# Layer two's features with all values first, three staged quads ahead of the block boundary, and twelve scatters without pacing

## The chip, the cores and the metric

The kernel runs on one core of a Trainium2 chip. The metric is the device time of one execution in microseconds, the median of several runs. A second number is used beside it: the span of one profiled execution, from its first to its last instruction.

## What is computed

Four layers on 2500 nodes of 256 features and 80,000 edges, sorted by destination: a graph attention layer with 4 heads, a mixture of eight experts (top two), a second graph attention layer with 8 heads, and a last mixture of experts. The change lies in the second graph layer. Cut to what matters there:

```
Qh = (x @ Wq + bq).reshape(N, 8, 32)
Kh = (x @ Wk + bk).reshape(N, 8, 32)
Vh = (x @ Wv + bv).reshape(N, 8, 32)
s = einsum('nhc,nhc->nh', Qh, Kh) / sqrt(32)          # one score for a node and head
alpha = leaky_relu(s[src] + s[dst], 0.2)              # for an edge (and one loop for a node)
m = segment_max(alpha, dst); e = exp(alpha - m[dst]); denom = segment_sum(e, dst)
attn = segment_sum(Vh[src] * (e / denom[dst]), dst)   # the messages
```

x here is the layer-normalised output of the first mixture of experts. Products are made in two parts (a high and a low one), three matmuls for each product.

## The kernel before

Nodes stand in 20 tiles of 128 rows, and five blocks (NB) of four tiles (SUB). Synchronisation is written by hand: each engine runs its own list of instructions, in the order of the code, and semaphores join them.

**The features (end of routed_experts, L1385 on).** After the last tile of the experts, each block b goes through these steps. GpSimd gathers the experts' answers back (`gather_back`, L1541). VectorE adds them (`combine`, L2121 and L2126; for blocks 0 and 1 GpSimd does it) and takes the row statistics (`norm`). ScalarE normalises (`second_norm`, L1871). TensorE turns the rows (`turn_rows`, L1736, three banks in turn), ScalarE and VectorE split them into a high and a low part (`highs`, L160; `lows`, L165). TensorE then makes the values (`values`: four products, two banks in turn, each freed by VectorE, which adds the bias and keeps them, L2152), queries and keys (`queries_and_keys`: for each half f of the columns one query product, freed by ScalarE's `queries`, L1896, and one key product, freed by VectorE's `products`, L2160, which multiplies both), and the scores (`node_scores`, L1767, kept by `keep_scores`, L2165). In the kernel before, the queries have one bank and the keys another, and the hand-written order mixes the three: values of blocks 0 and 1, queries and keys of 0, then block by block values, queries and keys, and scores.

SyncE stores each block of values, with its column of ones, to a table in memory (L1608), then the normalised rows (L1610), then the scores (L1612, after the last score). GpSimd waits for all five stores of the table (`all_rows_out`) and then gathers rows of it by source node.

**Quads and staging.** The edges form 157 groups of 512. Two groups are a quad: eight gathers of 128 rows, each one instruction of GpSimd. In the message stage groups are read from a ring of eight quads. 32 quads of turns 1 to 8 are gathered early: GpSimd gathers each into one of four staging places (L935, four quads or 32 gathers are a round; L926 copies the indices of the next round behind the first quad of this one), and SyncE stores it to memory (L986, 1 MB), to be loaded into the ring later. `BEGUN` says how many quads of round 0 are gathered ahead of the boundary between the features' block and the block of the edges; in the kernel before it is 1.

**The block of the edges.** It starts behind the boundary, where SyncE clears semaphores (L136) and releases the others. `edge_scores` looks up the source scores of all edges: 80 items, each two passes of 12 matmuls on TensorE (L768) and two reductions on VectorE (L713); ScalarE loads pairs of ids (L662, 8 KB each) and TensorE spreads them (L756). Beside that GpSimd's list is: the rest of round 0, the scatters of the 20 tiles' destination scores (`place_scores`, L592) and one gather (L638), then rounds 1 to 7. Its waits are paced by `looked`, the count of look-up passes: before scatters 4, 8, 12 and 16 for one item more each; in rounds 1 to 5 for 14 items a round, from item 4 on; before round 6 for all picks. `edge_weights` makes the softmax's weights, mostly on VectorE. GpSimd's list goes on with the first eight quads of the ring (L893) and then the direct quads of the message stage, half of the quads of turns 1 to 8 and all later ones. A gather into the ring waits for the sums (L1374) of the quad whose place it takes. In `pass_messages` SyncE counts landed groups (L1280), VectorE multiplies them by the weights (L1355) and TensorE sums them (L1374), 176 steps.

The lines that the change touches and the prediction follows:

```
for a in range(NT):
    if a and a % 4 == 0:
        pool.wait_ge(looked, a // 4 * (paced * SUBS))
        pool.sem_inc(stage.quad_begun, 1)
    place_score(pool, line, s.first_edge, node, a, scattered)
...
stage.begun = BEGUN
all_rows_out(pool)
gather_ahead(pool, s, stage)
```

## Time and profile before

| | us |
|---|---|
| median of three runs | 2303.47 |
| lowest and highest of the three | 2297.96, 2310.57 |
| the profiled execution | 2296.5 |
| its span | 2294.8 |

| engine | busy us | share of the span |
|---|---|---|
| TensorE (PE) | 1597.4 | 70% |
| VectorE (DVE) | 1644.1 | 72% |
| ScalarE (ACT) | 834.9 | 36% |
| GpSimd (POOL) | 1451.8 | 63% |

Stages of layer two in the span: features to the boundary at about 1168.5 us, look-ups to 1404.3, weights to about 1541, messages to 2009, dense part and last layer to 2294.8. Times in a timeline are microseconds from the span's start. PE stands for TensorE's matmuls, PEld for its weight loads, SPq and the like for an engine's sequencer; "idle before" in brackets is the time that the engine stood still just before the instruction, and behind the arrow what ended it. PEclk is the granted TensorE clock, 1.00 for 2.4 GHz and 0.50 for 1.2 GHz.

### The profile page before, as it was taken

The numbers are of one execution on the slowest core, as the hardware profiler recorded it, in microseconds if no ns is written. First come the engines' busy times: TensorE is split into PE (matmuls) and PEld (weight loads), VectorE is DVE, ScalarE is ACT, GpSimd is POOL, SyncE is SP. The second block draws the span as 40 slices with busy tenths as digits, with TensorE's granted clock in tenths as the row PEclk, the third lists the DMA queues.
The fourth block names the chain that finished last, engine by engine and source line by source line (L and its number), as shares of the span: only waits on it lengthen the run. The fifth ranks groups of instructions, "written<-read, shape, count | busy, mean of one in ns | idle before, by whom it ended". The sixth has DMA issues, their size and how long they took to land. (4 is left out here: it accounts for less than half of the span.)

```text
span 2294.8 us, 38473 instructions
## 1 busy us (share of the span) xinstructions
PE 1597.4 (70%) x9905; PEld 1294.3 (56%) x9983; DVE 1644.1 (72%) x2687; ACT 834.9 (36%) x2138; POOL 1451.8 (63%) x1557
## 2 busy tenths in 40 slices
PE   5598136888756665397779995026788989749498
PEld 4477025566544444397667774024566666548387
DVE  6688834999754556777448889963688888586766
ACT  4365100000000002476223332043566777425554
POOL 4777777777777774628067777787777777600050
PEclk9699557999887777598879998567899999879799
DMA  5646644666433335245163667653666666330101
GB/s 163 219 131 219 210 142 144 217 205 207 125 106 106 106 107 157 102 159 157 57 193 108 201 215 255 208 182 108 199 208 214 215 208 198 102 93 1 47 10 36
DMA packets 132988, 346.47 MB, mean 151 GB/s; under 512 B 39881, under 2 KB 66521, under 8 KB 119347
## 3 DMA queue, kind: packets, MB, share of 16 engines
q0 software_dynamic: 66144, 180.94, 27.3%
q1 hardware_dynamic: 63407, 158.51, 19.6%
q10 hardware_dynamic: 3364, 6.16, 0.8%
q8 instruction: 31, 0.51, 0.1%
q14 instruction: 42, 0.34, 0.0%
HBM read 262.24 MB, written 83.28 MB: 151 GB/s over the span
## 5 line engine op out<-in xcount | busy, mean ns | idle before, releaser
L1355 DVE TENSOR_TENSOR ms_msg<-e_ring,ms_ps_w 128x1040 f32<-128x1040 f32 (+1 forms) x352 | 436.1, 1239 | 341.6 <-SPq L1280 338.1
L1374 PE MATMUL ms_ps_m<-ms_msg,ms_pick 128*128 128x260 f32 x1408 | 408.5, 448 | 196.5 <-DVE ms_msg L1355 113.1
L893 POOL DMA_INDIRECT e_ring<-table,e_index x465 | 440.2, 947 | 141.5 <-issue 137.2
L1374 PEld LDWEIGHTS ms_ps_m<-ms_msg,ms_pick 128*128 128x128 f32 x1408 | 303.9, 224 | 301.1 <-issue 247.2
L1374 PE MATMUL ms_ps_m<-ms_msg,all_xn 128*128 128x272 f32 x1408 | 378.9, 432 | 106.1 <-issue 80.8
L893 POOL DMA_INDIRECT e_ring<-table,l_index x369 | 350.4, 950 | 114.3 <-issue 109.9
L1374 PEld LDWEIGHTS ms_ps_m<-ms_msg,all_xn 128*128 128x128 f32 x1408 | 283.1, 208 | 201.7 <-issue 142.8
L935 POOL DMA_INDIRECT w_staged<-table,l_stage_index x256 | 266.3, 1040 | 86.6 <-issue 65.3
L768 PE MATMUL sc_ps_e<-sc_keys,sc_hot 125*128 125x100 bf16 (+1 forms) x3840 | 291.9, 230 | 21.3 <-DVE all_xn L713 18.4
L768 PEld LDWEIGHTS sc_ps_e<-sc_keys,sc_hot 125*128 125x128 bf16 x3840 | 256.2, 98 | 68.9 <-DVE all_xn L713 24.6
L670 ACT ACTIVATE sc_rows<-sc_ps_b 125x512 bf16<-125x512 f32 x320 | 173.1, 596 | 225.0 <-remote 99.8
L713 DVE TENSOR_REDUCE all_xn<-sc_ps_e 128x800 f32 (+1 forms) x240 | 235.8, 984 | 18.2 <-PE sc_ps_e L768 12.9
L1300 ACT ACTIVATE ms_ps_w<-all_xn 128x16 f32 x176 | 33.0, 187 | 562.8 <-DVE ms_msg L1355 562.2
L935 POOL DMA_INDIRECT e_ring<-table,e_stage_index x160 | 160.9, 1006 | 48.6 <-issue 44.2
L1350 DVE TENSOR_TENSOR all_acc<-all_acc,ms_ps_m 128x260 f32 (+1 forms) x352 | 148.4, 422 | 2.2 <-DVE all_acc L1350 1.3
L1341 DVE SCALAR_TENSOR_TENSOR ms_pick<-graph_dst_col,graph_tile_base,ms_ps_lane 128x512 f32<-128x512 f32 x176 | 130.2, 740 | 2.0 <-issue 1.5
L2696 POOL TENSOR_TENSOR all_xn<-all_xn,last_b 128x256 f32<-128x256 f32 x20 | 19.4, 1006 | 175.1 <-DVEq L2638 175.1
L1305 ACT ACTIVATE ms_gap<-graph_lane_row,ms_offset 128x128 f32<-128x128 f32 x352 | 119.8, 387 | 0.0
L756 PE MATMUL sc_ps_b<-sc_pair,sc_which 128*128 (+1 forms) x242 | 82.5, 401 | 46.0 <-DMA sc_pair<-src_pair 29.5
L708 DVE TENSOR_SCALAR sc_hot<-sc_rows,all_node_of 125x1024 bf16<-125x1024 bf16 x160 | 81.3, 509 | 35.6 <-PE sc_ps_e L768 30.9
L1313 ACT ACTIVATE all_xn<-ms_gap,ms_one 128x256 f32<-128x256 f32 x176 | 89.5, 508 | 0.0
L1341 DVE SCALAR_TENSOR_TENSOR all_xn<-graph_dst_col,graph_tile_base,ms_ps_lane 128x256 f32<-128x256 f32 x176 | 83.2, 473 | 0.3
(515 smaller groups left out, 2722.0 us busy)
## 6 DMA issues: line engine op xcount, KB each, us to landing
ahead<-w_staged SPq DMA_DIRECT2D x32, 1056.0 KB
e_ring<-ahead SPq DMA_DIRECT2D x32, 1056.0 KB
ahead<-e_ring SPq DMA_DIRECT2D x20, 1040.0 KB, 4.4
e_ring<-ahead SPq DMA_DIRECT2D x20, 1040.0 KB
e_ring<-table,e_index POOLq DMA_INDIRECT x465, 2.8
all_acc<-ahead SPq DMA_DIRECT2D x27, 256.0 KB, 3.3
ahead<-all_acc SPq DMA_DIRECT2D x27, 256.0 KB, 2.1
e_ring<-table,l_index POOLq DMA_INDIRECT x369, 2.8
```

What stands on the lines that cost most here:

```text
L670: act.activation(rows[0:KEYS, q, half * HALF:(half + 1) * HALF], ps_b[(2 * q + half) % 4][0:KEYS, :], ACT.Copy).then_inc(rows_kept, 1)
L713: dve.tensor_reduce(edge[:, bass.ds(it * ITEM + sub * SL, SL), :], found, AX.X, ALU.max).then_inc(picked, 1)
L756: pe.matmul(ps_b[(2 * i + half) % 4][:, :], which[:, :], b[:, i, half * HALF:(half + 1) * HALF], start=True, stop=True).then_inc(spread, 1)
L768: mm = pe.matmul(ps_e[lane][:, t * SLOT:t * SLOT + C], hot[0:KEYS, q % HOTS, cols], keys[0:KEYS, part, :, :].rearrange("p g h -> p (g h)") ...
L893: pool.indirect_dma_start(out=g.ring[:, slot * QUAD + i // GT, i % GT, :], out_offset=None, in_=s.table[:, :], in_offset=bass.IndirectOffs ...
L935: pool.indirect_dma_start(out=stage.rows[:, b, t, :], out_offset=None, in_=s.table[:, :], in_offset=bass.IndirectOffsetOnAxis(ap=stage.ind ...
L1305: wide = act.activation(gap[:, t - OURS, :], s.lane_row[:, :], ACT.Abs, bias=offset[:, t:t + 1])
L1313: act.activation(pick[:, b, OURS:GT, :], gap[:, :, :], ACT.Relu, scale=-1.0, bias=one[:, 0:1]).then_inc(late_pick_ready, 1)
L1341: dve.scalar_tensor_tensor(out=pick[:, b, 0:OURS, :], in0=s.dst_col[:, bass.ds(group * GT, GT)][:, 0:OURS].unsqueeze(2).broadcast_to([P, O ...
L1350: dve.tensor_tensor(into, into, ps_m[(q - LATE) % DEPTH][:, 0:W], ALU.add).then_inc(added, 1)
L1355: dve.tensor_tensor(msg[:, b, :, 0:R].rearrange("p t (h o) -> p t h o", h=H), ring[:, bass.ds(slot, 1), :, :].rearrange("p a t (h o) -> p ...
L1374: mm = pe.matmul(ps_m[b][:, 0:W], pick[:, b, t, :], msg[:, b, t, :], start=t == 0, stop=t == GT - 1)
```

## The change

It has four parts. BEGUN goes from 1 to 3, so that 24 gathers stand ahead of the boundary and 8 of round 0 behind it. Of the scatters, with 8 heads, the first wait for look-ups stands before scatter 16, for one item; those before 4, 8 and 12 are gone. (With 4 heads, in layer one, `unpaced` is 0 and nothing changes.) All three engines take the values of all five blocks first and queries, keys and scores after them, with VectorE's combine and norm of blocks 3 and 4 ahead of values 1 and 2. Queries and keys get two banks each: banks 6 and 7 for f = 0, banks 4 and 5, which the values use until then, for f = 1; a product waits for its bank's use one block ago, and the first use of banks 4 and 5 waits for the last value.

```diff
-            each, late, paced = (22, 8, 3) if H == 4 else (14, 10, 1)
+            each, late, paced, unpaced = (22, 8, 3, 0) if H == 4 else (14, 10, 1, 12)
...
                 for a in range(NT):
-                    if a and a % 4 == 0:
-                        pool.wait_ge(looked, a // 4 * (paced * SUBS))
+                    if a > unpaced and a % 4 == 0:
+                        pool.wait_ge(looked, (a - unpaced) // 4 * (paced * SUBS))
...
-    BEGUN = 1
+    BEGUN = 3
...
-        turn_banks, dot_bank, v_banks, q_bank, k_bank = banks[0:3], banks[3], banks[4:6], banks[6], banks[7]
+        turn_banks, dot_bank, v_banks = banks[0:3], banks[3], banks[4:6]
+        q_banks, k_banks = (banks[6], banks[4]), (banks[7], banks[5])
...
-                        for weights, bank, summed, freed in ((w_q, q_bank, q_sum, q_ready), (w_k, k_bank, k_sum, product_ready)):
-                            if b * KB + f >= 1:
-                                pe.wait_ge(freed, b * KB + f)
+                        for weights, bank, summed, freed in ((w_q, q_banks[f], q_sum, q_ready), (w_k, k_banks[f], k_sum, product_ready)):
+                            if b >= 1:
+                                pe.wait_ge(freed, b * KB + f - 1)
+                            elif f == 1:
+                                pe.wait_ge(v_ready, NT)
...
 TensorE
                 turn_rows(0)
                 turn_rows(1)
                 values(0)
+                turn_rows(2)
                 values(1)
+                values(2)
+                turn_rows(3)
+                turn_rows(4)
+                values(3)
+                values(4)
                 queries_and_keys(0)
-                turn_rows(2)
-                values(2)
-                queries_and_keys(1)
-                node_scores(0)
-                turn_rows(3)
-                values(3)
-                queries_and_keys(2)
-                node_scores(1)
-                turn_rows(4)
-                values(4)
-                queries_and_keys(3)
-                node_scores(2)
-                queries_and_keys(4)
-                node_scores(3)
-                node_scores(4)
+                for b in range(1, NB):
+                    queries_and_keys(b)
+                    node_scores(b - 1)
+                node_scores(NB - 1)
...
 ScalarE
                 highs(1)
-                queries(0)
                 highs(2)
-                queries(1)
                 second_norm(3)
+                second_norm(4)
                 highs(3)
-                second_norm(4)
-                queries(2)
                 highs(4)
-                queries(3)
-                queries(4)
+                for b in range(NB):
+                    queries(b)
...
 VectorE
                 values(0)
-                values(1)
-                products(0)
-                lows(2)
-                values(2)
                 combine(3)
                 norm(3)
-                products(1)
-                keep_scores(0)
+                lows(2)
+                values(1)
                 combine(4)
                 norm(4)
+                values(2)
                 lows(3)
+                lows(4)
                 values(3)
-                products(2)
-                keep_scores(1)
-                lows(4)
                 values(4)
-                products(3)
-                keep_scores(2)
-                products(4)
-                keep_scores(3)
-                keep_scores(4)
+                products(0)
+                for b in range(1, NB):
+                    products(b)
+                    keep_scores(b - 1)
+                keep_scores(NB - 1)
```

(`queries` and `products` read `q_banks[f]` and `k_banks[f]` in place of `q_bank` and `k_bank`.)

## Rows read from the trace of the kernel before

**Rows 1.** Table by stage: stretch, busy of PE, PEld, DVE, ACT, POOL, PEclk, DMA share, GB/s
```profile
1086.50:1149.20 62.70, 48.95 (x268) 43.59 (x268) 30.36 (x77) 15.18 (x29) 7.77 (x9) 0.84 0.21 67
...
1181.70:1404.30 222.60, 208.83 (x2034) 175.53 (x2070) 189.28 (x239) 83.82 (x154) 171.96 (x173) 0.99 0.58 188
1404.30:1541.00 136.70, 21.32 (x126) 17.55 (x126) 119.86 (x113) 32.01 (x37) 107.08 (x102) 0.59 0.62 201
1541.00:2009.00 468.00, 378.58 (x1408) 283.13 (x1408) 339.03 (x526) 287.53 (x1054) 349.72 (x384) 0.89 0.57 183
```

**Rows 2.** Waits, 1535 to 2010 us: who waited for whom, total, times, longest
```profile
DVE ms_msg L1355 <- SPq L1280: 127.1, 45, 8.1
...
POOL e_ring L893 <- issue: 109.9, 356, 2.4
...
POOL e_ring L893 <- PE ms_ps_m L1374: 3.0, 10, 0.3
```

**Rows 3.** GpSimd's timeline: start, duration, instruction, idle before and what ended it
```profile
1095.76 0.95 POOL L1541 DMA_INDIRECT all_acc<-ahead,moe_slot  x1 [0.30 <-issue]
...
1150.30 0.98 POOL L935 DMA_INDIRECT w_staged<-table,l_stage_index  x1 [0.80 <-POOL l_stage_index L926]
...
1159.09 0.94 POOL L935 DMA_INDIRECT w_staged<-table,l_stage_index  x1 [0.30 <-issue]
...
1168.98 2.42 POOL L935 DMA_INDIRECT w_staged<-table,l_stage_index  x1 [8.72 <-SPq L136]
...
1181.07 1.07 POOL L935 DMA_INDIRECT w_staged<-table,l_stage_index  x1 [0.93 <-PE sc_ps_e L783]
...
1201.56 1.01 POOL L592 DMA_INDIRECT line<-all_score,graph_first_edge  x1 [0.30 <-PE sc_ps_e L768]
...
1230.29 1.10 POOL L935 DMA_INDIRECT w_staged<-table,l_stage_index  x1 [0.30 <-issue]
...
1449.81 0.22 POOL L926 COPY l_stage_index<-graph_src_col 128x32 int32<-128x32 int32 x1
...
1507.36 8.57 POOL L935 DMA_INDIRECT w_staged<-table,l_stage_index  x1 [0.30 <-issue]
```

**Rows 4.** Waits, 1168 to 1405 us, of GpSimd's gathers for look-ups
```profile
POOL w_staged L935 <- PE sc_ps_e L768: 9.0, 30, 0.3
```

**Rows 5.** The gathers of the experts' answers (L1541): from issue to landing
```profile
DMA to landing us min/median/max: 3.0/3.8/4.1
```

**Rows 6.** VectorE's timeline in the features
```profile
1091.99 0.42 DVE L2152 TENSOR_TENSOR all_acc<-moe_bank,w_bias_rows 128x256 f32<-128x256 f32 x1 [0.29 <-PE moe_bank L174]
...
1101.58 1.29 DVE L165 TENSOR_TENSOR w_xt_low<-moe_bank,w_xt_high 128x512 fp32r<-128x512 f32 x2 [0.31 <-ACT w_xt_high L160]
...
1106.50 1.66 DVE L2121 SCALAR_TENSOR_TENSOR all_x<-all_xn,moe_top,all_x 128x256 f32<-128x256 f32 x4
...
1112.61 0.16 DVE L1951 SCALAR_TENSOR_TENSOR moe_shift<-moe_mean,moe_rstd 128x4 f32<-128x4 f32 x1
...
1127.85 0.42 DVE L2152 TENSOR_TENSOR all_acc<-moe_bank,w_bias_rows 128x256 f32<-128x256 f32 x1 [1.81 <-PE moe_bank L174]
1129.06 0.42 DVE L2152 TENSOR_TENSOR all_acc<-moe_bank,w_bias_rows 128x256 f32<-128x256 f32 x1 [0.79 <-PE moe_bank L174]
...
1145.58 0.42 DVE L2152 TENSOR_TENSOR all_acc<-moe_bank,w_bias_rows 128x256 f32<-128x256 f32 x1 [0.29 <-PE moe_bank L174]
1148.33 0.75 DVE L2160 SCALAR_TENSOR_TENSOR moe_qk<-moe_bank,w_bias_cols,moe_query 128x512 f32<-128x512 f32 x1 [2.32 <-PE moe_bank L174]
...
1155.61 0.75 DVE L2160 SCALAR_TENSOR_TENSOR moe_qk<-moe_bank,w_bias_cols,moe_query 128x512 f32<-128x512 f32 x1 [2.70 <-PE moe_bank L174]
1158.33 0.75 DVE L2160 SCALAR_TENSOR_TENSOR moe_qk<-moe_bank,w_bias_cols,moe_query 128x512 f32<-128x512 f32 x1 [1.97 <-PE moe_bank L174]
...
1162.94 0.19 DVE L2165 TENSOR_SCALAR all_score<-moe_bank 128x32 f32<-128x32 f32 x1 [2.74 <-PE moe_bank L1767]
```

**Rows 7.** The page's part on DMA issues: SyncE's stores of staged quads, layer one's
```profile
ahead<-e_ring SPq DMA_DIRECT2D x20, 1040.0 KB, 4.4
```

More of the change, by code:

```diff
@@ L1895, in queries @@
                             act.wait_ge(product_ready, (b - 2) * KB + f + 1)
-                        act.activation(query[:, b % 2, f, :], q_bank[:, :], ACT.Identity, bias=w.bias_cols[:, 0, f:f + 1]).then_inc(q_ready, 1)
+                        act.activation(query[:, b % 2, f, :], q_banks[f][:, :], ACT.Identity, bias=w.bias_cols[:, 0, f:f + 1]).then_inc(q_ready, 1)
                 def second_norm(b):
@@ L2159, in products @@
                             dve.wait_ge(dot_ready, b - 1)
-                        dve.scalar_tensor_tensor(out=qk[:, b % 2, f, :], in0=k_bank[:, :], scalar=w.bias_cols[:, 1, f:f + 1], in1=query[:, b % 2, f, :],
+                        dve.scalar_tensor_tensor(out=qk[:, b % 2, f, :], in0=k_banks[f][:, :], scalar=w.bias_cols[:, 1, f:f + 1], in1=query[:, b % 2, f, :],
                                                  op0=ALU.add, op1=ALU.mult).then_inc(product_ready, 1)
```

## The prediction

> **What bounds the kernel now.** I read the table by stage first: from 1541.0 to 2009.0 us (layer two's messages) no engine is over 81% busy, VectorE 339 of 468 us, GpSimd 350 [rows 1]. So some engine waits for another. The table of waits names it: VectorE's product waited 127.1 us in 45 places for SyncE's count of landed rows, while GpSimd, which issues the gathers, waited only for its own issue (356 gaps of 0.3 us) and never longer than 0.3 us for TensorE's sums to free a ring place [rows 2]. The gathers are GpSimd's one queue: about 1.25 us from start to start, for the seven steps from 1150.30 to 1159.09 make 8.79 us [rows 3]. Busy time reads 75% only because that 0.3 us stands between them. GpSimd's timeline shows the queue unbroken from the block boundary on: first gather after it at 1168.98, first score scatter at 1201.56, first gather of round 1 at 1230.29, round 6 at about 1439.8 (its index copy at 1449.81 stands behind eight gathers) [rows 3]. Its waits for the look-ups are 30 of 0.3 us, the ordinary gap: no pacing wait held it [rows 4]. So a microsecond taken from GpSimd's queue anywhere after the boundary is a microsecond off the end, until something else holds it; what follows from 2009 on starts when the messages end and is not touched. Before the boundary GpSimd idles: from its last row gather at 1095.76 to 1150.30 it waits for the table, which needs the last values, and then issues only 8 gathers [rows 3].
>
> **Part 1: sixteen gathers cross the boundary.** Before, the boundary is followed by 24 gathers, 1168.98 to 1201.56 = 32.6 us. After, 8 remain. The first is slow (2.42 us); the ninth of before starts at 1181.07, of which 0.63 us is a wait for the key matmuls (gap 0.93 against 0.30) that only the third quad had. So 11.5 us stay and the scatters start 21.1 us earlier after the boundary [rows 3]. The 16 gathers cost 20.0 us ahead of it and are free there if all 24 end before the scores do (part 2). Each quad also has its 1 MB store, and SyncE now finds three at once: 4.4 us each at worst by the like stores [rows 7], so ScalarE's first pair loads may come up to 8.8 us later, or not at all later, since one store was already in flight before them. I take 1 us: they are 8 KB each. Either way it costs the end nothing: the look-ups have 14 us of slack (part 3). The Trainium skill (DMA: Bandwidth & Descriptors, Queues, rings and completion order) says that a DMA engine goes round its queues packet by packet; by that the loads slip in between the stores and the delay is near zero, against 8.8 us by the bound above. The sum is the same by both.
>
> **Part 2: the new order of the features.** When do the last values end? VectorE sets it, for combine and norm of blocks 3 and 4 (6.3 us each, 1106.50 to 1112.77) now stand between the values. Chain: values(0) end at 1092.4; combine(3), norm(3) to 1098.7; lows(2) 1.3, to 1100.0; values(1), two of four products waiting and two to be made while VectorE watches, 2 to 3.7 us, to 1103.5; combine(4), norm(4) to 1109.8 (their rows were fetched by the gather of 1095.76, landing in at most 4.1 us [rows 5]: no wait); values(2) 3.6, to 1113.4; turning and splitting blocks 3 and 4, about 3.7, to 1117.1; values(3) and (4), eight steps of 0.73 to 1.2 us (the step between fresh products is 1.2 us at the low TensorE clock, as behind 1127.85), 5.9 to 9.6 us. So the last eviction starts at about 1122 (1119 to 1127), against 1145.58 [rows 6].
> Then come all queries, keys and scores. From the last eviction to the first product 2.75 us (1145.58 to 1148.33); block 1 follows without scores in 5.45 (twice the 2.72 between a block's two products, 1155.61 to 1158.33); blocks 2 to 4 take 7.28 each (1148.33 to 1155.61); the second product 2.72; to the last score 4.61 (1158.33 to 1162.94): 37.4 us. The last score comes at 1159.4 against 1162.94, so the boundary is **3.5 us earlier** (6.5 earlier to 1.5 later) [rows 6]. The second pair of banks is worth nothing in this sum: a block's two products already follow each other at 2.72 us, TensorE's pace, and evictions of 0.7 us fit in. What it covers is block 1 right behind block 0, at most 1 us.
> GpSimd: its first gather comes 4.7 us after the last eviction (1145.58 to 1150.30), so at 1126.7; 24 x 1.25 = 30 us, to 1156.7. The last score is at 1159.4 and the boundary some 5.5 us after: 8 us of cover. Gathers at 0.95 us beside the same products show that neither slows the other [rows 3, 6].
>
> **Part 3: who is late next.** Relative to the look-ups GpSimd is 21.1 us further on. Round 1 began at 1230.29, where its wait asks for 4 of 80 items: 1181.7 + 4 x 2.78 = 1192.8 [rows 1, 3]; now 16 us of slack instead of 37. A round asks for 14 items, 39 us, and takes GpSimd 42, so the slack grows. Round 6 waits for all picks, 1404.3: it came at 1439.8, so 35.5 - 21.1 = 14.4 us are left. Unpacing the first 12 scatters removes waits that would be met anyway: on the clock of before the scatters now start at 1180.4, the fifth comes at 1186 and used to ask for one item, done at 1184.5. Only if the look-ups start late by the 8.8 us of part 1 would the old waits have cost anything, up to 7 us. I count 0. In the message stage VectorE starts at 1541 at the earliest by its own work [rows 1] and loses its 6.7 us at the front, but its 127 us of waits take up the rest, so GpSimd stays the bound. Its stalls beside VectorE's arithmetic (a gather of 8.57 us at 1507.36 [rows 3]) fall in a stretch that GpSimd meets in either kernel; whether that one comes again is chance, 7.6 us more or less.
>
> **Sum.** 21.1 + 3.5 = 24.6 us. The profiled execution took 2296.5 us (span 2294.8), so 2271.9 by it; it lies 7 us under the median of the runs, 2303.47, and from the median the sum gives **2279 us**.
>
> **Rivals.** (a) *The values come late, but not that late*: TensorE stops and starts between VectorE's norms and stays at 1.2 GHz, the last eviction at 1133. Then the boundary is 7.5 us later and 21.1 - 7.5 = 13.6 us are won: 2290. For it: the stretch already runs at a mean of 0.84 [rows 1]. Against: from values(3) on nothing interrupts it. The Trainium skill (TensorE: Matmul & The Clock Gate, HAM oscillation) says that an engine which keeps waiting between short bursts falls back to the low clock each time; applied to every value it gives 1127 to 1133 by the steps above. (b) *Another bound takes the head start*: the look-ups, begun late behind three stores or slowed by gathers that meet them earlier, end over 14.4 us later relative to the boundary, and round 6 waits for them; each further microsecond is lost. Delayed by 30 us, 9 are left: 2294. Against: the look-ups ran beside gathers all along. (c) *Slower*: all 37.4 us of queries, keys and scores now stand behind the last values, where only 17.4 stood (1145.58 to 1162.94). If the norms between them eat what the order was to win and the values end where they did, the boundary is 20 us later and the 21.1 us are gone; from a last eviction at 1147 on the kernel is slower. At 1150, and the first two blocks at the low clock (5.45 us more each), the boundary is 35 us later: +14 us, 2318. Against: the values alone need 30 us of the 54 they had. (d) *It does not do what it says*: VectorE finds the first messages' rows landed, but the message stage is held elsewhere (ring places, loads of staged quads), and nothing moves beyond the 3.5 us: 2300. Against: no wait of that kind in [rows 2].
>
> **How the numbers follow.** Forecast 0.72, by itself 2267 to 2287 (boundary 6.5 earlier to 1.5 later, the stall of 7.6 us gone or doubled, the medians' spread); (a) 0.11, (b) 0.06, (d) 0.06, (c) 0.05. The range down to the forecast's low end and up to (a) is 2267 to 2291. A measurement of this kernel tells 0.5% (11.5 us) from no change: faster takes the forecast and (a), 0.83; (b) and (d) are within, 0.12; slower 0.05.
>
> **What would show it.** Right: the last value eviction near 1122, three quads of gathers from about 1127 to 1157, the last score near 1159, eight gathers between the boundary and the first scatter, round 6 after the last pick, and VectorE's first message without its 8 us wait for rows, with GpSimd still gapless to the end. Wrong: gathers of rounds 1 to 6 with gaps over 0.3 us for TensorE, a last value after 1135, GpSimd still issuing when the last score is kept, or ring waits of GpSimd in the message stage.

## The result and the profile after

The changed kernel takes 2275.28 us in the median (2268.52 to 2278.49), the kernel before beside it 2303.41 us: a ratio of 0.9875 (95% interval 0.9856 to 0.9893), 28.1 us less. The forecast was 24.6 us less, 2279. A second measurement of the same kernel (m_after below) gives 0.9876.

The profiled execution took 2276.1 us (before 2296.5), its span is 2274.4, and the difference of the two spans, 20.4 us, can be split up. The page, the sizes and shares of the engines:

```profile
span 2274.4 us, 38547 instructions
...
PE 1596.1 (70%) x9983; PEld 1288.3 (57%) x9983; DVE 1645.4 (72%) x2687; ACT 834.9 (37%) x2138; POOL 1447.4 (64%) x1557
```

No engine's busy time moved by more than 5 us: the time came out of waiting. GpSimd's timeline of after, the lines that answer to [rows 3]:

```profile
1097.55 1.20 POOL L1542 DMA_INDIRECT all_acc<-ahead,moe_slot  x1 [0.30 <-issue]
...
1131.44 0.98 POOL L935 DMA_INDIRECT w_staged<-table,l_stage_index  x1 [0.80 <-POOL l_stage_index L926]
...
1160.36 0.95 POOL L935 DMA_INDIRECT w_staged<-table,l_stage_index  x1 [0.30 <-issue]
1171.32 2.38 POOL L935 DMA_INDIRECT w_staged<-table,l_stage_index  x1 [10.02 <-SPq L136]
...
1182.76 1.01 POOL L592 DMA_INDIRECT line<-all_score,graph_first_edge  x1 [0.30 <-issue]
...
1210.36 1.17 POOL L935 DMA_INDIRECT w_staged<-table,l_stage_index  x1 [0.30 <-PE sc_ps_e L768]
...
1436.38 0.22 POOL L926 COPY l_stage_index<-graph_src_col 128x32 int32<-128x32 int32 x1
...
1511.35 1.23 POOL L893 DMA_INDIRECT e_ring<-table,l_index  x1 [0.79 <-POOL l_index L862]
```

24 gathers now stand between 1131.44 and the boundary, eight behind it. The last of the 24 ends at 1161.31, and 10.02 us pass before the next. What GpSimd's queue does at the end of the block stands in the table of line L1490 of before (duration in ns three times, start in us), which is L1491 in after:

```profile
L1490 POOLq DRAIN  x1: 14191/14191/14191, 1153.3 to 1153.3; - x1
```

```profile
L1491 POOLq DRAIN  x1: 23537/23537/23537, 1146.3 to 1146.3; - x1
...
L1491 SPq DRAIN  x1: 7/7/7, 1168.4 to 1168.4; - x1
```

Each engine's queue has such an instruction, DRAIN, at the end of the block. GpSimd's is over 7.5 us after its last gather ends in before (1167.51 against 1160.03) and 8.6 us after it in after (1169.86 against 1161.31). SyncE's, which follows the last score and its store, is over at 1166.7 in before and 1168.4 in after. So in both kernels GpSimd's was the last of all engines, and the next gather starts 1.5 us behind it.

VectorE's timeline of after in the features, to be read against [rows 6]:

```profile
1096.66 1.66 DVE L2116 SCALAR_TENSOR_TENSOR all_x<-all_xn,moe_top,all_x 128x256 f32<-128x256 f32 x4
...
1102.78 0.16 DVE L1946 SCALAR_TENSOR_TENSOR moe_shift<-moe_mean,moe_rstd 128x4 f32<-128x4 f32 x1
...
1126.72 0.42 DVE L2147 TENSOR_TENSOR all_acc<-moe_bank,w_bias_rows 128x256 f32<-128x256 f32 x1 [0.29 <-PE moe_bank L174]
1129.47 0.75 DVE L2155 SCALAR_TENSOR_TENSOR moe_qk<-moe_bank,w_bias_cols,moe_query 128x512 f32<-128x512 f32 x1 [2.32 <-PE moe_bank L174]
...
1159.49 0.75 DVE L2155 SCALAR_TENSOR_TENSOR moe_qk<-moe_bank,w_bias_cols,moe_query 128x512 f32<-128x512 f32 x1 [1.97 <-PE moe_bank L174]
...
1164.59 0.19 DVE L2160 TENSOR_SCALAR all_score<-moe_bank 128x32 f32<-128x32 f32 x1 [3.23 <-PE moe_bank L1770]
```

The last value eviction is 18.9 us earlier (1126.72 against 1145.58), the last score 1.65 us later (1164.59 against 1162.94). The table of waits of after in the messages (from 1540 to 1990 us), against [rows 2]:

```profile
POOL e_ring L893 <- issue: 104.6, 338, 2.4
DVE ms_msg L1355 <- SPq L1280: 97.0, 41, 6.3
```

and, from the same table over 1510 to 1990 us, GpSimd's waits for a free place of the ring:

```profile
POOL e_ring L893 <- PE ms_ps_m L1374: 2.7, 9, 0.3
```

VectorE still waits for rows, 97.0 us instead of 127.1, and GpSimd is never held by a ring place for longer than its ordinary 0.3 us gap: the message stage stayed GpSimd's. VectorE's first message, which waited 8.1 us for its rows before, now waits only for ScalarE (VectorE's timeline of after):

```profile
1547.51 1.25 DVE L1355 TENSOR_TENSOR ms_msg<-e_ring,ms_ps_w 128x1056 f32<-128x1056 f32 x1 [1.17 <-ACT ms_ps_w L1300]
```

The table by stage of after (columns as in [rows 1]):

```profile
1092.90:1127.10 34.20, 22.12 (x135) 20.86 (x136) 23.05 (x67) 7.87 (x16) 4.63 (x5) 0.79 0.26 87
1127.10:1165.00 37.90, 37.08 (x199) 32.14 (x197) 8.69 (x17) 6.90 (x10) 23.19 (x26) 0.96 0.56 170
1189.60:1409.80 220.20, 213.39 (x2072) 175.39 (x2070) 187.41 (x238) 83.82 (x154) 171.53 (x168) 0.99 0.57 185
1541.00:1986.00 445.00, 364.28 (x1404) 275.18 (x1405) 343.88 (x533) 287.42 (x1056) 332.91 (x365) 0.92 0.58 184
```

The span cut at events that both traces have (the start of VectorE's first value, and on GpSimd's queue the rest), in us:

| stretch | before | after | difference |
|---|---|---|---|
| start to first value | 1089.8 | 1092.9 | +3.1 |
| to the first gather behind the boundary | 79.2 | 78.4 | -0.8 |
| to the first scatter | 32.6 | 11.4 | -21.1 |
| scatters, to round 1 | 28.7 | 27.6 | -1.1 |
| rounds 1 to 5 | 209.5 | 216.0 | +6.5 |
| round 6 to the ring's first gather | 95.1 | 85.0 | -10.1 |
| the ring, first to last gather | 467.2 | 468.8 | +1.5 |
| last gather to the end | 292.6 | 294.3 | +1.7 |

The first row lies ahead of everything that was changed; over the profiles below that event stands between 1089.9 and 1096.8. So a profile alone is worth no more than some 7 us in its total, and the experiments' profiles are read from that event on. Their times are compared by the ratio to the kernel before, which ran beside each of them, since that kernel's own median moved between 2301.6 and 2306.1 us.

The 21.1 us came to the decimal. The boundary did not come 3.5 us earlier, rounds 1 to 5 became longer, and the weights' stage became shorter by a gather of 8.57 us that is not there. Those three are what the experiments are about.

### The profile page after: what moved, and what is told of

It reads as the page before. It is cut to its first block and busy times, and to the rows that moved or that the text cites. A ratio compares the mean times of both kernels' runs of the same rounds, so it can differ in the third digit from the quotient of the medians.

```text
span 2274.4 us, 38547 instructions
## 1 busy us (share of the span) xinstructions
PE 1596.1 (70%) x9983; PEld 1288.3 (57%) x9983; DVE 1645.4 (72%) x2687; ACT 834.9 (37%) x2138; POOL 1447.4 (64%) x1557
## 5 line engine op out<-in xcount | busy, mean ns | idle before, releaser
L1374 PE MATMUL ms_ps_m<-ms_msg,all_xn 128*128 128x272 f32 x1408 | 365.5, 421 | 90.7 <-issue 72.5
L1374 PEld LDWEIGHTS ms_ps_m<-ms_msg,all_xn 128*128 128x128 f32 x1408 | 275.8, 203 | 180.2 <-issue 124.5
L768 PE MATMUL sc_ps_e<-sc_keys,sc_hot 125*128 125x100 bf16 (+1 forms) x3840 | 291.5, 230 | 20.4 <-DVE all_xn L713 16.6
L713 DVE TENSOR_REDUCE all_xn<-sc_ps_e 128x800 f32 (+1 forms) x240 | 236.0, 985 | 18.8 <-PE sc_ps_e L768 13.7
L756 PE MATMUL sc_ps_b<-sc_pair,sc_which 128*128 (+1 forms) x320 | 100.7, 399 | 39.5 <-DMA sc_pair<-src_pair 32.1
```

Of the source, the lines that this page charges most:

```text
L713: dve.tensor_reduce(edge[:, bass.ds(it * ITEM + sub * SL, SL), :], found, AX.X, ALU.max).then_inc(picked, 1)
L756: pe.matmul(ps_b[(2 * i + half) % 4][:, :], which[:, :], b[:, i, half * HALF:(half + 1) * HALF], start=True, stop=True).then_inc(spread, 1)
L768: mm = pe.matmul(ps_e[lane][:, t * SLOT:t * SLOT + C], hot[0:KEYS, q % HOTS, cols], keys[0:KEYS, part, :, :].rearrange("p g h -> p (g h)") ...
L1374: mm = pe.matmul(ps_m[b][:, 0:W], pick[:, b, t, :], msg[:, b, t, :], start=t == 0, stop=t == GT - 1)
```

## Experiments

**The parts alone: a_begun3 and b_order.** First the kernel before with three quads ahead of the boundary and nothing else:

```diff
-    BEGUN = 1
+    BEGUN = 3
```

> The kernel before with BEGUN = 3 alone; order, banks and pacing as before. Theory (the end follows GpSimd's queue behind the boundary): the last value stays at about 1145.6, 24 gathers then run to about 1180, GpSimd is late and the boundary comes some 12 to 14 us later; but 21.1 us have left the queue behind it, so the scatters start 7 us earlier and the kernel is 7 us faster (ratio 0.997). Rival (the gain is that of the features and of an earlier boundary): the boundary is 12 to 14 us later and so is the end, ratio 1.006.

Measured: 2307.94 us, ratio 1.0031 (1.0011 to 1.005). The rival was nearer: three quads ahead by themselves don't pay. Its GpSimd timeline:

```profile
1179.98 0.94 POOL L935 DMA_INDIRECT w_staged<-table,l_stage_index  x1 [0.30 <-issue]
1190.94 2.39 POOL L935 DMA_INDIRECT w_staged<-table,l_stage_index  x1 [10.02 <-SPq L136]
...
1202.38 1.01 POOL L592 DMA_INDIRECT line<-all_score,graph_first_edge  x1 [0.30 <-issue]
...
1214.40 0.97 POOL L592 DMA_INDIRECT line<-all_score,graph_first_edge  x1 [7.17 <-PE sc_ps_e L768]
```

Values end late in this kernel, so the 24 gathers run on to 1180.92, 17.3 us past the last score (1163.65). The boundary follows them, again by 10.02 us. So the scatters start no earlier than in the kernel before (112.5 us after the first value, against 111.8). And before the fifth scatter there is a wait of 7.17 us that neither the kernel before nor the changed one has.

Then the changed kernel with one quad ahead and the old pacing, which leaves the order and the banks:

```diff
-    BEGUN = 3
+    BEGUN = 1
-            each, late, paced, unpaced = (22, 8, 3, 0) if H == 4 else (14, 10, 1, 12)
+            each, late, paced, unpaced = (22, 8, 3, 0) if H == 4 else (14, 10, 1, 0)
```

> The new order with its two pairs of banks alone; BEGUN = 1 and the scatters paced as before. Theory: the last value comes 22 us earlier, the last score and the boundary at most 2 us earlier; the end moves by that, 0 to 3 us (ratio 0.999 to 1.000). Rival (the order by itself shortens the path): most of the 28 us, ratio 0.989 to 0.992.

Measured: 2298.79 us, 0.9984 (0.9973 to 0.9996), as the theory had it. The order brings the boundary forward by 4.1 us (first value to first gather behind it: 75.1 against 79.2) and no more. Its worth is that the table is complete while 37.9 us of queries, keys and scores are still to come, under which 24 gathers fit. Order and three quads together make 12 to 14 us (c_paced, next; by the ratio and by the medians), with the scatters unpaced 28, and neither makes 5 alone.

**The scatters' pacing: c_paced, f_hold_store, j_paced_hold, k_begun3_unpaced.** The changed kernel with the waits before scatters 4, 8 and 12 put back:

```diff
-            each, late, paced, unpaced = (22, 8, 3, 0) if H == 4 else (14, 10, 1, 12)
+            each, late, paced, unpaced = (22, 8, 3, 0) if H == 4 else (14, 10, 1, 0)
```

> The changed kernel with the scatters paced as before. In the changed kernel's profile the scatters start 11.4 us behind the first gather after the boundary and the look-ups 18 us behind it. Theory one (the prediction: the waits are met anyway): no difference, ratio to the kernel before 0.987 to 0.988. Theory two (the look-ups start late behind three stores, so the wait for one item holds the fifth scatter 4 to 5 us): the kernel is 4 to 5 us slower than with the whole change, ratio 0.989 to 0.990, and the profile shows one gap of 4 to 5 us before a scatter.

Measured: 2287.35 us, 0.9948 (0.993 to 0.9965), behind the changed kernel by 17 us by the ratio and by 11 us by the two profiles from the first value on. Theory two was right, and the wait is longer than it said. In its timeline of GpSimd, the fifth scatter:

```profile
1193.12 0.97 POOL L592 DMA_INDIRECT line<-all_score,graph_first_edge  x1 [7.38 <-PE sc_ps_e L768]
```

The old wait costs 7.4 us; most of the rest is a long gather (8.57 us at 1513.10), for which see below. The wait is there because the look-ups start later: 18.6 to 18.8 us behind the first gather after the boundary in every kernel with 24 gathers ahead and the stores as they were, 13.1 us with eight. ScalarE's timeline, the first two loads of pairs of ids; the second is issued only when the first has landed, so a row runs from the issue of the first to the end of the issue of the second. Before:

```profile
1170.50 2.45 ACTq L662 DMA_DIRECT2D sc_pair<-src_pair  x2
```

After:

```profile
1172.85 5.32 ACTq L662 DMA_DIRECT2D sc_pair<-src_pair  x2
```

So one load of 8 KB takes 2.9 us longer to land, now that three stores of 1 MB are issued around it and not one. To separate them, in the changed kernel SyncE issues those stores only when the two loads have landed:

```diff
+            if placed:
+                sp.wait_ge(pair_in, 32)
```

> The changed kernel, with SyncE's stores of staged quads held until the first two pair loads have landed. Theory: the look-ups begin 12 to 13 us behind the first gather after the boundary, as in the kernel before, not 18; they end 5 us earlier; the end does not move, for GpSimd's queue sets it (ratio 0.987 to 0.990). Rival (the late look-ups cost the end what they are late): 5 us faster, 0.985 to 0.987.

The same two loads on ScalarE's timeline of this kernel:

```profile
1174.89 1.76 ACTq L662 DMA_DIRECT2D sc_pair<-src_pair  x2
```

The row shrinks to 1.76 us and the look-ups start 12.3 us behind the boundary: the stores were the cause. The time is 2289.73 us, 0.9918 (0.9886 to 0.995). Look-ups that start and end more than 6 us earlier bring the end nothing, as the slack of 14.4 us in the prediction says; the kernel got 10 us slower by the ratio, and its profile has a gather of 9.69 us. With the old pacing and held stores together (both diffs above):

> One look: the changed kernel with the scatters paced as before and the stores held until two pair loads have landed. With the pacing alone the fifth scatter waited 7.4 us. Theory (that wait is the look-ups' delay behind three stores): look-ups start 12 to 13 us behind the boundary's first gather and the gap before the fifth scatter is 0 to 2 us. Rival (the look-ups are late for another reason): gap of 7 us.

Measured once: 2284.51 us; the look-ups start 10.5 us behind the boundary, earlier than expected, and scatters to round 1 take 27.54 us, with no gap at the fifth scatter. So the pacing wait costs 7.4 us only because the stores delay the look-ups. The last one, the kernel before with BEGUN = 3 and unpaced scatters, its features in the old order:

> The kernel before with BEGUN = 3 and the first twelve scatters unpaced; order and banks as before. BEGUN = 3 alone was 0.3% slower than before, with a wait of 7.2 us before the fifth scatter. Theory: the wait goes, the rest stays; 7 us faster than that run, ratio 1.000. Rival (unpaced scatters get in the way of the look-ups, or nothing is won because the next wait takes over): ratio 1.003 as in that run.

Measured: 2310.71 us, 1.0008 (0.9988 to 1.0029). Unpacing gives 6.9 us back at the scatters (27.91 against 34.83 in a_begun3). In the profile rounds 1 to 5 take 5.0 of them again (217.3 against 212.3), and the weights' stage has a long gather of 9.72 us where a_begun3 has a long index copy of 8.11 us (below). By the ratios the kernel is 5 us faster than a_begun3, which the two intervals don't quite separate.

**One more quad: g_begun4.** If GpSimd's queue is all, 32 gathers ahead should give the rest:

```diff
-    BEGUN = 3
+    BEGUN = 4
```

> The changed kernel with BEGUN = 4, all 32 gathers of round 0 ahead of the boundary. In all four profiles with 24 gathers the first gather behind the boundary comes 10.0 us after the last one ahead of it, whatever the scores do. Theory (GpSimd's end of block plus 10 us sets the boundary): boundary 10 us later, 11.4 us gone behind it, of which the slow first instruction keeps 1.5, and look-ups with 4 stores in front: end within 3 us of the changed kernel, ratio 0.987 to 0.990. Rival (the prediction's reckoning: the boundary comes 5.5 us after the last score unless gathers are still running): boundary at most 3 us later and the kernel 8 us faster, 0.984.

Measured: 2291.26 us, 0.9922 (0.9893 to 0.9952), so slower than the changed kernel by 11 us by the ratio, and a little beyond what the theory allowed. The 32 gathers end at 1172.10, 6.8 us after the last score; the first instruction of GpSimd behind the boundary, now a scatter, comes 10.6 us after that. From the first value to the first scatter are 89.2 us, against 89.9 with three quads: the fourth quad's 11.4 us behind the boundary had only moved ahead of it, past the cover. In the profile a gap of 2.95 us before the seventeenth scatter, one of 2.14 before round 1 and a gather of 8.57 us did the rest.

**The second pair of banks: d_one_pair.**

```diff
-        q_banks, k_banks = (banks[6], banks[4]), (banks[7], banks[5])
+        q_banks, k_banks = (banks[6], banks[6]), (banks[7], banks[7])
...
-                            if b >= 1:
-                                pe.wait_ge(freed, b * KB + f - 1)
-                            elif f == 1:
-                                pe.wait_ge(v_ready, NT)
+                            if b * KB + f >= 1:
+                                pe.wait_ge(freed, b * KB + f)
```

> The changed kernel with one bank for queries and one for keys, as before. Theory (evictions of 0.7 us fit beside the next product): the products of VectorE stay 2.72 us apart, the last score comes at most 1 us later, end unchanged (ratio 0.987 to 0.988). Rival (the second pair lets TensorE run ahead): five blocks of queries and keys take 1 us more each, the boundary comes 3 to 5 us later, ratio 0.989 to 0.990.

Measured: 2273.4 us, 0.9896 (0.9872 to 0.992). The last eviction to the last score takes 37.74 us with one pair and 37.87 with two: the banks are worth nothing that can be seen.

**Rounds 1 to 5: e_small_hot.** In the changed kernel GpSimd's timeline at round 1 reads:

```profile
1213.08 1.19 POOL L935 DMA_INDIRECT w_staged<-table,l_stage_index  x1 [0.30 <-PE sc_ps_e L768]
1214.57 0.94 POOL L935 DMA_INDIRECT w_staged<-table,l_stage_index  x1 [0.30 <-issue]
```

and VectorE's timeline beside it:

```profile
1212.96 0.49 DVE L708 TENSOR_SCALAR sc_hot<-sc_rows,all_node_of 125x1024 bf16<-125x1024 bf16 x1 [0.25 <-PE sc_ps_e L768]
1215.67 0.48 DVE L708 TENSOR_SCALAR sc_hot<-sc_rows,all_node_of 125x1024 bf16<-125x1024 bf16 x1
```

Gathers alternate, 0.95 and 1.19 us, and the long one always lies over the one-hot instruction of an item's look-up: 67 of 67 long gathers of this stretch in after, 36 of 36 before, the rest short. Two gathers then take 2.75 us, just the time of an item, so the pair falls on the next one-hot again. The test narrows that instruction in layer two from the third item on, leaving the looked-up values of most columns out of the computation:

```diff
+                cols = slice(0, ITEM * P if first or H == 4 else 16)
```

> The changed kernel, in which VectorE's one-hot of layer two (L708) compares only 16 of its 1024 columns from the third item on: the look-ups of the other columns use those of an earlier item, so part of the computation is left out, while every matmul, reduction, gather and wait stays. In five profiles rounds 1 to 5 of GpSimd's gathers took 209.5 to 216.0 us, and more where more gathers took 1.2 us for 0.95; in the two kernels compared each of those lies over an L708. Theory (L708 blocks the gather that it meets, and the gathers fall into step with it): with L708 at 0.1 us the long gathers are gone and the five rounds take 201 to 204 us, the end 8 to 12 us earlier (ratio to the kernel before 0.984). Rival (each wait for the count of look-ups costs the quarter microsecond): long gathers as before, 212 to 216 us, ratio 0.988.

The group of VectorE's one-hots from round 1 on in the table of instructions by line (how many; least, median and most ns of one; when), in after:

```profile
L708 DVE TENSOR_SCALAR sc_hot<-sc_rows,all_node_of x71: 485/486/599, 1213.0 to 1405.1; 125x1024 bf16<-125x1024 bf16 x71
```

in e_small_hot:

```profile
L709 DVE TENSOR_SCALAR sc_hot<-sc_rows,all_node_of x71: 230/231/464, 1214.7 to 1396.1; 125x16 bf16<-125x16 bf16 x71
```

and GpSimd's timeline of e_small_hot:

```profile
1215.72 0.95 POOL L936 DMA_INDIRECT w_staged<-table,l_stage_index  x1 [0.30 <-issue]
1216.97 0.95 POOL L936 DMA_INDIRECT w_staged<-table,l_stage_index  x1 [0.30 <-issue]
```

No gather of the 160 is long, though 68 of them lie over a one-hot, and rounds 1 to 5 take 200.8 us: a gather's length goes with the one-hot's, and that costs 8.7 us before and 15.2 after. The whole came to 2274.92 us, 0.9843 (0.9802 to 0.9884), as the theory had it, but its interval takes in the changed kernel's ratio. From round 6 to the ring it takes 101.7 us instead of 85.0, with gathers of 9.72 and 8.57 us among them.

**The long gathers of the weights' stage: m_after, l_break, n_idle.** Where such a gather stands, b_order shows best. GpSimd's timeline:

```profile
1482.96 9.73 POOL L935 DMA_INDIRECT w_staged<-table,l_stage_index  x1 [0.30 <-issue]
```

VectorE's timeline beside it (x4 is four instructions back to back, with their time together):

```profile
1482.97 3.02 DVE L1158 SCALAR_TENSOR_TENSOR all_xn<-all_xn 128x640 f32<-128x640 f32 x4
1485.91 3.02 DVE L1158 SCALAR_TENSOR_TENSOR all_acc<-all_acc 128x640 f32<-128x640 f32 x4
1488.85 3.02 DVE L1159 TENSOR_TENSOR all_acc<-all_acc,all_xn 128x640 f32<-128x640 f32 x4
1492.02 5.08 DVE L1154 TENSOR_TENSOR all_xn<-all_xn,e_dst_line 128x640 f32<-128x640 f32 x4 [0.15 <-DVE all_acc L1159]
```

The gather begins with the train of twelve instructions and ends 0.8 us after it. In the kernel before, 1507.36 + 8.57 = 1515.93 stands beside a train that ends at 1515.11. Number of them per profile: none in after and a_begun3, two in b_order and e_small_hot, one in before and each of the other kernels so far. In a_begun3 it is GpSimd's copy of the ring's indices, which takes 0.41 us in after, that lasts to the end of a train:

```profile
1534.89 8.11 POOL L862 COPY l_index<-graph_src_col 128x32 int32<-128x32 int32 x1
```

The train alone is not enough, though. In after GpSimd's timeline beside the first train reads

```profile
1493.89 0.95 POOL L935 DMA_INDIRECT w_staged<-table,l_stage_index  x1 [0.30 <-issue]
1495.14 1.16 POOL L935 DMA_INDIRECT w_staged<-table,l_stage_index  x1 [0.30 <-issue]
```

and VectorE's

```profile
1493.91 3.05 DVE L1158 SCALAR_TENSOR_TENSOR all_xn<-all_xn 128x640 f32<-128x640 f32 x4
```

A gather starts 0.02 us ahead of the train, as it does in b_order 0.01 us ahead, but takes 0.95 us, and those behind it take 1.16 or 1.17 each. Every kernel has two such trains. Of the 26 in thirteen profiles (l_break's, below, are broken up) 13 have a long gather or copy over them and 13 have none. The same kernel again, unedited:

> The changed kernel once more, beside the three kernels of this call on the same chip. Expected: ratio to the kernel before 0.986 to 0.990, first gather behind the boundary 10.0 us after the last one ahead of it, no scatter with a gap, look-ups starting 18.6 us behind the boundary.

Measured: 2274.47 us, 0.9876 (0.9858 to 0.9895). The profile repeats the first: 67 of 67 long gathers over one-hots, round 6 to the ring 85.5 us, none over 2.03 us. So far as two profiles of one kernel tell, these gathers are not chance from one execution to the next. Next, breaking the train, each of the twelve instructions waiting for the one before it:

```diff
-                dve.wait_ge(by_head, heads_done[0] - GH + 1)
+                dve.wait_ge(by_head, heads_done[0] if one_by_one else heads_done[0] - GH + 1)
```

> The changed kernel, in which each of VectorE's twelve instructions of L1158 and L1159 waits for the one before it (two trains of twelve in the weights' stage of layer two). In eight of ten profiles one or two gathers of GpSimd took 8.6 to 9.7 us, each from within the first of these instructions, or just ahead of it, to the end of the train. Theory (the gather waits for a gap between VectorE's instructions): no gather in the stage over 3 us; with on average one stall of 8 us gone, 4 to 9 us faster than the changed kernel of this call (ratio to before 0.983 to 0.986). Rival (it waits for something else in that stage): stalls of 8 to 9 us as before, and no gain.

VectorE's timeline of this kernel:

```profile
1491.53 3.40 DVE L1158 SCALAR_TENSOR_TENSOR all_xn<-all_xn 128x640 f32<-128x640 f32 x4
```

and GpSimd's:

```profile
1492.66 1.38 POOL L935 DMA_INDIRECT w_staged<-table,l_stage_index  x1 [0.30 <-issue]
```

Measured: 2276.51 us, 0.9886 (0.987 to 0.9902). Four instructions take 3.40 us instead of 3.02, gathers over them 1.4 us, against 1.17 over the unbroken train in after, and none is long. As the changed kernel has no long one either, this shows no gain and no cure. Last, GpSimd gets 180 clears of one column to do just before round 1:

```diff
+            for turn in range(3):
+                for part in range(60):
+                    pool.memset(s.idle[:, part:part + 1], 0.0).then_inc(idled, 1)
+                pool.wait_ge(idled, 60 * (turn + 1))
```

> The changed kernel with 180 one-column clears of a scratch tile on GpSimd between the last scatter's gather and round 1, worth 10 to 20 us by the like ones in the trace (0.1 us and what stands between them). Theory (the end follows GpSimd's queue behind the boundary one to one): the end moves by as much as round 1 does in the profile, ratio 0.993 to 0.998. Rival (the look-ups or VectorE set the end, so 10 us of slack are there): under 3 us.

GpSimd's timeline of n_idle, the clears and the first gather of round 1:

```profile
1211.30 5.73 POOL L644 MEMSET all_idle<- 128x1 f32 x180
...
1217.99 0.96 POOL L941 DMA_INDIRECT w_staged<-table,l_stage_index  x1 [0.96 <-POOL all_idle L644]
```

The stretch from the scatters to round 1 takes 35.0 us, 7.2 more than in m_after, and the end comes 12.0 us later: 2286.52 us, 0.9924 (0.9906 to 0.9941). Rounds 1 to 5 take 213.8 us, 2.1 less, and with a gather of 8.57 us at 1515.65 the stretch from round 6 to the ring takes 8.0 more: 7.2 - 2.1 + 8.0 = 13.1. So the theory's one to one did not hold: of the shift itself 5.1 us reach round 6, and the ring takes 1.0 of them back, which speaks against the rival (under 3 us); the other 8.0 are a long gather that m_after's profile does not have.

No kernel tried beats the changed one: d_one_pair and l_break equal it within their intervals, and e_small_hot leaves work out.

## Why the prediction was right, and where it was not

**Part 1 held.** "The scatters start 21.1 us earlier after the boundary": 32.58 - 11.44 = 21.14. GpSimd's queue as the bound held too: n_idle's delay reached the end, less the 2.1 us of rounds 1 to 5, and f_hold_store's earlier look-ups did not. Round 6 began at 1426.4, 15.3 us after the last pick ended at 1411.1, where 14.4 were forecast.

**"I take 1 us" for the loads behind three stores was wrong.** They cost the look-ups 5.5 us (18.68 against 13.15), within the bound of 8.8. The Trainium skill (DMA: Bandwidth & Descriptors, Queues, rings and completion order) has the engines go round the queues packet by packet, from which I had estimated a delay near zero; from the first load's issue to the second's, which waits for it, were 5.32 us against 2.45, and 1.76 without the stores, so the measurement decides against that estimate. In the end this cost nothing, because of the next point.

**"Unpacing the first 12 scatters ... I count 0" was wrong.** The condition that the prediction itself named, look-ups late, was met: the wait would have cost 7.38 us in c_paced. Unpacing does not win against the kernel before; it keeps the head start from being spent at the scatters.

**Part 2's features held in their durations.** From the first value to the last value's eviction: 55.79 us before, 33.84 after, which is 1123.6 on the clock of before, where 1122 was forecast (1119 to 1127). combine and norm of a block took 6.3 us as before; values(1) and (2) 3.9 us each, where 2 to 3.7 and 3.6 stood. From the last eviction to the last score 37.87 us, forecast 37.4, with 2.75 to the first product exactly. The stretch of the values ran at a granted clock of 0.79, part of it at the low level, its last 7 us at 1.00, and ended earlier than the 1127 to 1133 of the estimate that hung on the Trainium skill (TensorE: Matmul & The Clock Gate, HAM oscillation): the measurement is 1123.6, so rival (a) did not come. The banks at nothing: shown.

**The step that failed: the boundary "3.5 us earlier", with "8 us of cover" for the 24 gathers.** From the first value it came 78.4 us after, 0.8 earlier than before; forecast 3.5. Of the 2.75 us, 2.1 are the last score itself: 71.7 us after the first value, where the forecast's 1159.4 makes 69.6 (over the kernels with the new order it lies between 69.8 and 71.7). The other 0.7 is the distance from the score to the boundary, and there the reasoning was wrong: I had the boundary "some 5.5 us after" the scores, from a kernel with eight gathers, where it is 6.04 us (before) or 5.25 (b_order). The prediction took the scores for what the boundary follows; it follows the later of SyncE's and GpSimd's DRAIN. In b_order SyncE's is the later (over at 1164.2, GpSimd's at 1146.1), and the first gather comes 1.4 us behind it. In before it is GpSimd's already, by 0.8 us. With 24, the first gather behind the boundary comes 10.0 us after the last one ahead of it ends, wherever the score stands: 1161.31 to 1171.32 in after, with the score 6.7 us before it; 1159.44 to 1169.45 in c_paced, the score 7.8 us before; 1180.92 to 1190.94 in a_begun3, the score 27.3 us before. GpSimd ended 3.3 us ahead of the last score in after, where 10.0 - 5.25 = 4.8 were needed: there was no cover left, 1.5 us were lost, and a fourth quad could bring nothing. The second profile of the same kernel (m_after) has the last score 70.5 us after the first value and the first gather 77.4 after it, 1.8 earlier than before.

**Not in the sum at all: the time of rounds 1 to 5.** The head start moved GpSimd's gathers fully into step with VectorE's one-hots, 67 long ones instead of 36, and the rounds took 6.5 us more. **"Whether that one comes again is chance":** the size was right (8.57 us; stage 10.1 us shorter without it). The changed kernel had none in either of its two profiles, and n_idle, shifted by 7.2 us, has one; whether the word is wrong two profiles can't settle.

So the forecast was met with errors on both sides, and that they cancel is luck: 6.5 us of longer rounds against a long gather that stayed away. By the two profiles: 24.6 - 2.75 (boundary) + 1.1 (scatters) - 6.5 (rounds) + 10.1 (weights' stage) - 3.2 (ring and end) - 3.1 (ahead of the first value) = 20.3, against 20.4 of the spans. The medians say 28.1; the 7 us between are the profile of before lying so far under its median, and which stretch that is was not seen. Of the rivals, (c), everything behind late values, is what a_begun3 and k_begun3_unpaced look like (no gain at all), and the new order is what kept the changed kernel from it.

**Open.** Of the 10.0 us between GpSimd's last gather in one block and its first in the next, 8.55 pass until its DRAIN is over and 1.46 behind that; what the DRAIN waits for is not shown, only that it is over 7.5 us after eight gathers' last, 8.6 after 24 and 9.2 after 32 (g_begun4). Nor is it shown why a gather over a train of VectorE is long in one kernel and not in another that meets it at the same distance, or that breaking the train would remove one where it occurs; l_break on c_paced or n_idle, which have one, would have told and was not run.

## What to carry to other kernels

When one engine's queue sets the end, moving its instructions across a block boundary is worth just their time, but only while they finish early enough ahead of the last other work: read the engine's own distance from its last instruction to the boundary's release, its DRAIN included, beside the distance from that other work, and take the later. Look at what the moved transfers run into on the queues of the first consumers behind the boundary, and at pacing waits that were free only with the old timing. And expect a few microseconds either way, far from the change, from where long instructions of a neighbouring engine fall on the queue; two kernels that differ by less can't be judged by their parts.

## What the runs showed that I had not expected

- A gather's instruction of 0.95 us takes 1.19 when it lies over VectorE's 0.49 us one-hot (bf16, 125x1024), and 0.95 again when that is 0.23 us. The two queues lock: two gathers with their gaps, 2.75 us, are one item of look-ups. The Trainium skill (SBUF — State Buffer, Who interferes with whom) says that a VectorE instruction in a two-port mode, which a tensor_scalar can enter, and GpSimd lock each other out of their shared ports for a whole instruction. Here a gather that meets the one-hot is longer by some 0.25 us, 67 times; which mode the one-hot runs in, no run here shows.
- A gather that begins within 1.2 us of the start of twelve VectorE instructions of 0.74 us on 128x640 fp32 rows can last to the end of them: 9.73 us in b_order, 8.57 in before. It needn't: at the same distance from the train it took 0.95 us in after, and the gathers behind it 1.17. With a short wait between the instructions, gathers over them took 1.4 us.
- The end of a block with gathers on GpSimd: 10.01 to 10.02 us from the end of the last gather to the start of the next, the same in all eleven profiles with 24 of them ahead. With eight ahead it is 8.95 us in before.
- From the issue of a load of 8 KB to the end of the issue of the next, which waits for it to land: 2.45 us beside one store of 1 MB, 5.32 beside three, 1.76 with the stores held back.
